# A cross-attention and mixture-of-experts kernel: the first row of maxima is sent ahead of the second context, and GpSimd handles the first context ahead of other heads' weight products

**Profiler page.** One profiled execution on the slowest core, in us unless ns is written; L12 is line 12 of the kernel. 1 busy time (PEld: TensorE's weight loads), 2 busy tenths in 40 slices (PEclk: granted clock), 3 DMA queues, 4 the chain that ended last, 5 costly groups with the idle time before them and its releaser, 6 DMA issues.

```text
span 3221.7 us, 40836 instructions
## 1 busy us (share of the span) xinstructions
PE 3179.9 (99%) x15118; PEld 2534.7 (79%) x15118; DVE 2389.6 (74%) x4882; ACT 2017.8 (63%) x2356; POOL 1333.2 (41%) x894
## 2 busy tenths in 40 slices
PE   7999999999999999999999999999999999999999
PEld 5777777778777777778777777777877778777787
DVE  5777777777777777777777777777777777777766
ACT  4666666666666666666666666666666666676555
POOL 5333443334333343334443344333433334225566
PEclk8999999999999999999999999999999999999999
DMA  2000000000000000000000000000000000105553
GB/s 82 1 17 1 17 1 1 18 1 18 1 18 1 18 1 1 17 1 18 1 18 1 18 1 18 1 1 18 1 18 1 18 1 1 40 3 122 120 129 76
DMA packets 31707, 67.48 MB, mean 21 GB/s; under 512 B 8339, under 2 KB 9620, under 8 KB 31124
## 3 DMA queue, kind: packets, MB, share of 16 engines
q1 hardware_dynamic: 31508, 64.88, 7.8%
HBM read 61.72 MB, written 2.62 MB: 20 GB/s over the span
## 4 chain that ended last, share of the span: by engine, by line
PE 96%; DVE 1%; POOL 1%; issue 1%; ACT 0%; DMA 0%; POOLq 0%; SPq 0%; DVEq 0%; ACTq 0%
PE st L593 12%; PE st L596 12%; PE side L535 11%; PE op L606 11%; PE op L612 11%; PE st L599 11%; PE op L609 11%; PE side L629 3%; PE st L716 2%; PE st L718 2%; PE st L717 2%; PE side L528 1%; PE op L620 1%; PE op L623 1%; PE side L530 1%; PE side L529 1%
## 5 line engine op out<-in xcount | busy, mean ns | idle before, releaser
L473 POOL TENSOR_TENSOR p_lo<-p_full,p_hi 128x1024 fp32r<-128x1024 f32 x320 | 819.7, 2562 | 1753.1 <-ACT p_hi L877 1753.1
L1156 DVE TENSOR_REDUCE m_part<-side 128x1 f32<-128x400 f32 x2016 | 1072.7, 568 | 502.3 <-PE side L535 502.2
L874 ACT ACTIVATE p_full<-st 128x1024 f32<-128x1024 f32 x768 | 788.8, 1027 | 876.8 <-PE st L599 848.5
L877 ACT ACTIVATE p_hi<-st 128x1024 fp32r<-128x1024 f32 x768 | 784.9, 1022 | 0.0
L1139 DVE TENSOR_TENSOR p_lo<-p_full,p_hi 128x1024 fp32r<-128x1024 f32 x448 | 545.5, 1218 | 85.6 <-ACT p_hi L877 85.6
L535 PE MATMUL side<-cT_hi,qT_hi 96*128 96x400 f32 x2016 | 554.5, 346 | 0.0
L593 PE MATMUL st<-qT_hi,cT_hi 97*128 97x512 f32 x1664 | 540.8, 406 | 11.9 <-DMA qT_hi<-m_row 11.1
L596 PE MATMUL st<-qT_lo,cT_hi 96*128 96x512 f32 x1664 | 524.3, 396 | 0.0
L606 PE MATMUL op<-p_hi,v_hi 128*97 128x512 f32 x1536 | 487.6, 398 | 1.6 <-DVE p_lo L1139 1.6
L612 PE MATMUL op<-p_hi,v_lo 128*97 128x512 f32 x1536 | 480.4, 394 | 0.0
L609 PE MATMUL op<-p_lo,v_hi 128*97 128x512 f32 x1536 | 480.4, 394 | 0.0
(11 more groups left out here) (171 smaller groups left out, 3072.1 us busy)
## 6 DMA issues: line engine op xcount, KB each, us to landing
w_rep<-w_rows SPq DMA_DIRECT2D x64, 512.0 KB, 6.6
keys_nat<-in_ctx_keys SPq DMA_DIRECT2D x16, 672.0 KB, 6.0
keys_tur<-in_ctx_turned SPq DMA_DIRECT2D x16, 600.4 KB, 4.8
gud_raw<-in_moe_w SPq DMA_DIRECT2D x2, 1152.0 KB, 7.7
out_x<-x SPq DMA_DIRECT2D x8, 256.0 KB, 2.0
x<-in_x SPq DMA_DIRECT2D x1, 1920.0 KB, 12.7
qT_hi<-m_row SPq DMA_DIRECT2D x64, 4.0 KB
oT<-e_row SPq DMA_DIRECT2D x64, 4.0 KB
```

The source lines that it names most:

```text
L473: pool.tensor_tensor(p_lo[:, slot(s), :], p_full[:, s % 2, :], p_hi[:, slot(s), :].bitcast(F32), ALU.subtract).then_inc(s_lo_pool, 1)
L874: act.activation(p_full[0:m, s % 2, :], made, ACT.Exp, scale=SCALE)
L877: act.activation(p_hi[0:m, slot(s), :], made, ACT.Exp, scale=SCALE).then_inc(s_ex, 1)
L1156: dve.tensor_reduce(m_part[:, k % NT, k // NT:k // NT + 1], where[:, 0:MAXW], AX.X, ALU.max).then_inc(s_drain, 1)
```

**Old kernel.**

| | before |
|---|---|
| median of 3 runs | 3225.38 us (3225.15 to 3226.61) |
| profiled execution, its own time / span in the profile | 3223.51 / 3221.7 us |
| busy share of the span: TensorE, VectorE, ScalarE, GpSimd | 99%, 74%, 63%, 41% |
| granted TensorE clock, mean of the span | 0.997 |
| granted TensorE clock at 29 to 30, 30 to 31, 31 to 40, 46 to 48, 48 to 50 us | 1.00, 0.74, 0.50, 0.61, 1.00 |
| ScalarE has kept the weight products of the last heads (A_hi) | at 29.39 us |
| GpSimd shifts the natural keys (keys_nat) in | 2.84 us |
| GpSimd makes cT_lo and the tail of cT_hi in | 3.42 and 0.32 us |

**Task.**

```python
def _L0_xattn_ref(x, context, Wq, Wk, Wv, Wo, bo):
    q = (x @ Wq).reshape(B, Nq, HEADS, DIM_HEAD).transpose(0, 2, 1, 3)
    k = (context @ Wk).reshape(B, Nc, HEADS, DIM_HEAD).transpose(0, 2, 1, 3)
    v = (context @ Wv).reshape(B, Nc, HEADS, DIM_HEAD).transpose(0, 2, 1, 3)
    sim = jnp.einsum('bhid,bhjd->bhij', q, k) * SCALE
    attn = jax.nn.softmax(sim, axis=-1)
    out = jnp.einsum('bhij,bhjd->bhid', attn, v)
    out = out.transpose(0, 2, 1, 3).reshape(B, Nq, HEADS * DIM_HEAD)
    return out @ Wo + bo
...
x = x + _L0_xattn_ref(_layernorm(x), ctx_768, Wq, Wk, Wv, Wo, bo)
x = x + _L0_ffn_ref(_layernorm(x), router_weight, router_bias, ...)
```

**Modification.** SyncE sends the first row of maxima before it waits for s_v and loads the second context. GpSimd no longer makes A_lo of heads 4 to 7 first: it shifts the turned keys as soon as cT_hi[0] is there (s_ch), makes their lo part and the tail, then waits for keys_nat and shifts it, then makes A_lo of heads 4 to 7, and after that v_hi and v_lo. The shift and the split are each cut into two functions for this; in the later groups they run in the same order as before. The shift of the turned keys and the split behind it are now linked by a semaphore.

```diff
--- before.py
+++ after.py
@@ -300,8 +300,8 @@
                     sp.wait_ge(s_drain, jobs_at(g)["Y"][-1] + 1)
                 sp.dma_start(oT[OW:OW + 1, :].rearrange("o (a b) -> o a b", b=P), e_row[:, g % 2, :]).then_inc(s_er, 16)
 
+            send_max_row(J0_T + 1, 0)
             load_context(1, NGB)
-            send_max_row(J0_T + 1, 0)
 
             def load_moe_weights(part, lo, hi):
                 sp.dma_start(gud_raw[:, lo:hi, :, :], moe_w[:, lo:hi, :, :]).then_inc(s_mw[part], 16)
@@ -407,34 +407,40 @@
                 ins = pool.memset(earlier[:, a, 0:a], 1.0)
             ins.then_inc(s_const, 1)
 
-            pool.wait_ge(s_abk, 1)
-            pool.tensor_tensor(A_lo[:, 4:8, :], A_raw[:, 4:8, :], A_hi[:, 4:8, :].bitcast(F32),
-                               ALU.subtract).then_inc(s_Ap, 1)
-
-            def shift(cols, tiles):
+            def shift_turned(cols):
+
+                return pool.tensor_scalar(keys_tur[:, cols], keys_tur[:, cols], keys_tur[:, NC:KEYS], None, ALU.subtract)
+
+            def shift_values(tiles):
 
                 n = tiles.stop - tiles.start
-                pool.tensor_scalar(keys_tur[:, cols], keys_tur[:, cols], keys_tur[:, NC:KEYS], None, ALU.subtract)
                 return pool.tensor_tensor(keys_nat[:, tiles, :], keys_nat[:, tiles, :],
                                           keys_nat[:, S:S + 1, :].to_broadcast([P, n, DC]), ALU.subtract)
 
-            def split_lo(half, cols, tiles):
+            def turned_lo(half, cols):
                 full = slice(cols.start, min(cols.stop, FULL * P))
                 pool.tensor_tensor(cT_lo[half][:, full], keys_tur[:, full],
                                    cT_hi[half][0:DC, full].bitcast(F32), ALU.subtract)
                 if cols.stop == NC:
                     pool.tensor_tensor(cT_hi[half][0:DC, NC:NC + TAIL], keys_tur[:, FULL * P:NC],
                                        cT_hi[half][0:DC, FULL * P:NC].bitcast(F32), ALU.subtract)
+
+            def values_lo(half, tiles):
                 return pool.tensor_tensor(v_lo[half][:, tiles, 0:DC], keys_nat[:, tiles, :],
                                           v_hi[half][:, tiles, 0:DC].bitcast(F32), ALU.subtract)
 
+            pool.wait_ge(s_ch, 1)
+            link(shift_turned(slice(0, NC)))
+            turned_lo(0, slice(0, NC))
             pool.wait_ge(s_nat, 16)
-            pool.wait_ge(s_ch, 1)
-            shift(slice(0, NC), slice(0, S)).then_inc(s_ss, 1)
+            shift_values(slice(0, S)).then_inc(s_ss, 1)
+            pool.wait_ge(s_abk, 1)
+            pool.tensor_tensor(A_lo[:, 4:8, :], A_raw[:, 4:8, :], A_hi[:, 4:8, :].bitcast(F32),
+                               ALU.subtract).then_inc(s_Ap, 1)
             pool.wait_ge(s_ss, 1)
             pool.tensor_copy(v_hi[0][:, :, 0:DC], keys_nat[:, 0:S, :]).then_inc(s_sh, 1)
             pool.wait_ge(s_sh, 1)
-            split_lo(0, slice(0, NC), slice(0, S)).then_inc(s_v, NGB)
+            values_lo(0, slice(0, S)).then_inc(s_v, NGB)
 
             for c in (2, 3):
                 heads = slice(4 * c, 4 * c + 4)
@@ -447,7 +453,8 @@
                 if i == 0:
                     pool.wait_ge(s_nat, 16 * (b + 2))
                     pool.wait_ge(s_tur, 16 * (b + 2))
-                shift(slice(i * MAXW, (i + 1) * MAXW), PIECES[i]).then_inc(s_ss, 1)
+                shift_turned(slice(i * MAXW, (i + 1) * MAXW))
+                shift_values(PIECES[i]).then_inc(s_ss, 1)
 
             def piece_hi(b, i, g):
 
@@ -460,7 +467,8 @@
 
             def piece_lo(b, i, g):
                 pool.wait_ge(s_sh, g + 2)
-                split_lo((b + 1) % 2, slice(i * MAXW, (i + 1) * MAXW), PIECES[i]).then_inc(s_v, 1)
+                turned_lo((b + 1) % 2, slice(i * MAXW, (i + 1) * MAXW))
+                values_lo((b + 1) % 2, PIECES[i]).then_inc(s_v, 1)
 
             def x2_rest(c):
                 pool.wait_ge(s_xxh, c + 1)
```

**Outcome.** Change in run time: -0.19%.

The changed kernel took 3219.64 us (median of 22 executions, 3215.83 to 3220.56) against 3225.73 for the kernel before in the same sessions. The ratio is 0.9981, 95% interval 0.9974 to 0.9987: 6.1 us gained, where 8.4 were forecast. The time lies above the range of 3215.2 to 3219.2. The traced execution of the changed kernel took 3219.23 us (span 3217.4).

The account below looks back on a forecast made before the run. The prediction took TensorE's first scores, waiting for the DMA of the row of maxima, to bound the head: starting at about 33.7 instead of 42.05, 8.4 us sooner. So 3225.38 - 8.4 gave 3217.0 us, range 3215.2 to 3219.2.

Parts of the forecast that it names:

- That the DMA of the row bounds the start of TensorE's scores, and that it would leave the context's traffic: In the head, the row's DMA still ends last; issued at about 31.35, priced like the first tokens (2.30), lands near 33.65.
- the strongest way to the other side: Row's DMA takes 5.55 us, second context issued right behind; TensorE starts near 37.0, 3220.3 us; chance within 0.2% 0.11.
- That GpSimd's split of the first context would end near 26.8 us, and its A_lo for the second group's queries at 23.1: GpSimd's 14.75 us of work starts at 11.03 with one A_lo (0.97) added; those queries start at 23.37.
- That the row of maxima would stay ready at 31.28: In the head, the row is in SBUF at 31.28 us before; after the change its DMA is issued at about 31.35.
- That the gain is to be taken from the median: The 8.4 us by which TensorE's first scores start sooner were subtracted from 3225.38, giving 3217.0 us.

**Why the prediction came out wrong in size, step by step.**

**The main cause.** The forecast was a gain of 8.4 us, to 3217.0; the gain of the medians was 6.1. TensorE's granted clock in the head is high in some executions and low in others. The forecast took the one trace of before, in which it was high, for the typical execution. In most executions, judged by their times beside the traced ones, it is low. The row of maxima is then made 4 to 5 us later (35.59 us against 31.27 in two traces of the changed kernel), and the new order of the sends has no slack to hide that. In executions with a high clock the change is worth 3223.51 - 3215.16 = 8.35 us (first scores at 42.05 and 33.29 us); with a low one the first scores start at 44.03 and 37.62, 6.4 us apart, and the medians, 3225.73 and 3219.64, are 6.1 apart. The two traced executions with a low clock are 7.5 us apart (3226.76 and 3219.23). The 1.1 us beyond the head are not settled: the clock of the kernel before fell once more at 96 to 98 us, which that of the changed kernel did not.

**That the DMA of the row bounds the start of TensorE's scores, and that it would leave the context's traffic: right.** TensorE's wait for it fell from 11.09 to 2.34 us, and the DMA itself from 5.55 to 1.86. The forecast priced it at 2.30, from 128 KB of tokens. The Trainium skill, in "DMA: Bandwidth & Descriptors", section "Anatomy of one DMA — SWDGE (gpsimd) path", puts the fixed cost of a DMA near 2.0 us, for DMAs that GpSimd issues. This one is issued by SyncE, so it does not test that figure, but it comes out close: 1.86 us for a 4 KB row.

**That the row's DMA would cost its old 5.55 us anyway, beside the second context, the strongest way to the other side: did not happen.** The context was issued right behind it, at 36.42 against 35.62, and the row took 1.86 us.

**That GpSimd's split of the first context would end near 26.8 us, and its A_lo for the second group's queries at 23.1: right.** They ended at 26.96 and 23.01. With the send put first and GpSimd's order left alone, the row of maxima was as late (35.74 us), so it is not the moved work that made it late.

**That the row of maxima would stay ready at 31.28: the step that failed.** In a second trace of the changed kernel it was ready at 31.27, with the scores at 33.29 and a time of 3215.16. In the first trace it was ready at 35.59, with GpSimd, VectorE and TensorE alike up to 16 us and the clock at 0.50 behind that. The forecast asked of the clock only what it would do after 31.3 us. The row is made by a chain of TensorE and VectorE in which VectorE sets the pace at the full clock (busy 4.00 of 4.00 us) and TensorE at half of it. This chain had 5 us of slack in the kernel before, 31.28 against a send at 36.36, and none after. That stood in the rows of before, but the chain was not questioned. Matmuls added to hold the clock up in the changed kernel gave 3218.04 us and executions from 3216.74 to 3218.67, though VectorE's waits for them cost about 2.4 us (row ready at 33.65).

**That the gain is to be taken from the median: failed too.** The traced execution of before took 3223.51 us, 1.87 under the median of 3225.38 that the 8.4 us were taken from. Of the 31 executions of the kernel before that were timed beside the experiments 8 lay between 3222.94 and 3223.52 and 23 from 3224.34 up. Of the 22 of the changed kernel 2 lay at 3215.8 to 3215.9, 3 at 3218.1 to 3218.3 and 17 from 3219.16 to 3220.56. From 3223.51, less 8.4, the sum gives 3215.1, and the second trace of the changed kernel took 3215.16. By these times, and by the traces (clock low in the head at 3219.23, 3219.39, 3219.49 and 3226.76 us, high at 3215.16 and 3223.51), executions with a high clock are the rarer ones, and the medians compare low with low. Only six executions without added matmuls were traced, so this share is inferred from the times.

**Where the low clock's cost went before.** In a second trace of the kernel before, 3226.76 us, the row was ready at 36.64 instead of 31.28, but the scores started only 1.98 us later, since GpSimd's work up to the end of the split, begun at 21.87 instead of 19.72, ended last anyhow. The old order hid 3.4 of 5.4 us. With the new order the delay reaches the scores in full, 33.29 against 37.62. The difference, 4.33 less 1.98, is 2.35 us, and 2.3 are missing between 8.4 and 6.1. That the two agree so closely is in part luck, as each kernel has few traces and the open 1.1 us stand beside it.

**What each half of the change brings: the whole median gain.** With the send put first alone the kernel took 3219.58 us, with GpSimd's order alone 3219.57. With the row ready near 35.6, the split in its old place (37.69) ends as the row lands, and the second context, asked for at 27, is out of the row's way. Only with the high clock should the halves differ, which is argued and not shown; their fastest executions, 3216.52 and 3215.06, point that way but were not traced.

What starts the clock falling in one execution and not in the other is not settled by a trace here: in the two traces of the changed kernel TensorE's instructions start within 0.02 us of each other up to 15.2 us. The Trainium skill, in "TensorE: Matmul & The Clock Gate", section "Part 1: The HAM clock gate (the "warmup" mystery)", says that what watches TensorE's activity runs freely and is not reset when a kernel starts, so the moment at which the clock changes varies from run to run, by 0.5 us either way. That the moment varies, the traces show, but by far more: the full rate came at 13.5 us in the first trace of the kernel before and near 31 us in the second. No run here shows that the free run is the reason.

**What to carry to other kernels.**

Before a gain is read from one trace, set the traced execution's own time beside the spread of the others: one that lies 1.9 us under the median may have a stretch, or a clock, that most executions do not have, as here. When a change takes away the wait that ended last, ask how much slack the next chain had and what in it varies, above all matmuls at a clock that may be 0.50 or 1.00; the old wait may have been hiding that. In a head with gaps between its matmuls, count with both clocks.

**What the runs showed of the hardware that was not expected.**

The granted clock fell while TensorE had work, not only behind a long idle stretch: in the changed kernel it went from 1.00 to 0.52 in the stretch from 16 to 20 us, behind four microseconds with TensorE busy for 2.96. In the second trace of the same kernel TensorE was busy for the same 2.96 us and the clock did not fall. Nor did steady work bring the clock up soon: in the second trace of the kernel before, and in those with either half of the change alone, TensorE was busy 4.00 of 4.00 us from 20 to 24 and from 24 to 28 us at half rate, and its matmuls went over to the full rate only near 28.6 us (either half alone) or near 31 us.

Of the stretch before the first change of the clock the PEclk column can't be trusted: in the second trace of the kernel before it shows 1.00 from 12 to 28 us, while four 400-column matmuls took 1.70 us together at 13.40, where they took 1.00 in the first trace. The spacing of like matmuls tells which level it was.
